# Four passes of a quantised layer in cyclic orders of whole numbers, with the preparations of every part moved to other places

### What does this kernel compute?

```python
def _L2_ffn_ref(x, w_gate, w_up, w_down):
    BLOCK, W_BITS, ACT_BITS = 32, 4, 16
    def act_qdq(x):                       # one scale for the whole tensor
        qmax = 2.0 ** (ACT_BITS - 1) - 1.0
        scale = jnp.maximum(jnp.max(jnp.abs(x)) / qmax, 1e-12)
        return jnp.clip(jnp.round(x / scale), -qmax - 1.0, qmax) * scale
    def fixed_qdq_u16(x):
        scale = 1.0 / 65536.0
        return jnp.clip(jnp.round(x / scale), 0.0, 65535.0) * scale
    def lpbq_dequant(w):                  # a scale per 32 columns
        ...
    x = act_qdq(x)
    up = act_qdq(x @ lpbq_dequant(w_up).T)
    gate = act_qdq(x @ lpbq_dequant(w_gate).T)
    sig = fixed_qdq_u16(jax.nn.sigmoid(gate))
    gate = act_qdq(gate * sig)
    o = act_qdq(gate * up)
    return o @ lpbq_dequant(w_down).T

x = x + _L0_xattn_ref(_layernorm(x), ...)   # part 1a: bias table, attention
x = x + _L0_ffn_ref(_layernorm(x), ...)     # part 1a: attention; part 1b: 4 experts
x = x + _L1_xattn_ref(_layernorm(x), ...)   # part 1b, stage three
x = x + _L1_ffn_ref(_layernorm(x), ...)     # part 1b, stage three
x = x + _L2_xattn_ref(_layernorm(x), ...)   # part 1b, stage three
x = x + _L2_ffn_ref(_layernorm(x), ...)     # part 2
x = x + _L3_xattn_ref(_layernorm(x), ...)   # part 3
x = x + _L3_ffn_ref(_layernorm(x), ...)     # part 3
```

### What does the change do?

- Part 1a: the table of the bias is made by BF16 products of three thirds instead of float32 ones, on loads with a semaphore of their own; half of the weight loads are issued by ScalarE. The weights of part 1b's first stage are loaded at the 16th element of part 1a, into the buffer of the later activation.
- Part 1b: the weights of stage three and of part 2 are loaded at the seventh block; VectorE does one step of their preparation behind each block from the twelfth. The orders of stage three are turned, and each element gets its maximum over features for part 2.
- Part 2: the activation, up, gate and their products stay whole numbers and the scales are carried in columns. The passes follow cyclic orders with three buffers (four for the residual), ScalarE takes some roundings, and every pass is unrolled. Beside pass one VectorE takes steps that prepare part 3.
- Part 3 has no setup; it reads the mask of its rows from DRAM in the form it needs.

```diff
 part 1a, VectorE and TensorE
+            dve.wait_ge(bias_in, 16 * len(bias_loads))
+            then(nc.vector.tensor_copy(bucket_bf, bucket))
+            then(nc.vector.tensor_copy(emb_bf, emb))
+            for part in range(2):
+                for lower in range(part + 1, 3):
+                    at = slice(lower * BUCKETS, (lower + 1) * BUCKETS)
+                    then(nc.vector.tensor_tensor(emb[at, :], emb[at, :], emb_bf[at, :], ALU.subtract))
+                    then(nc.vector.tensor_copy(emb_bf[at, :], emb[at, :]))
...
+            pe.wait_ge(thirds_done, N_THIRDS)
+            for k in range(KEYS):
+                n, j = k // 32, k % 32
+                last = nc.tensor.matmul((xs, xp)[n // 2][:, n % 2, j * HEADS:(j + 1) * HEADS], bucket_bf[:, KEYS - 1 - k:KEYS - 1 - k + TOK],
+                                        emb_bf, start=True, stop=True)
+            last.then_inc(setup_pe, 1)
             pe.wait_ge(weights_in, 16 * len(weight_loads))
             pe.wait_ge(consts_done, N_CONSTS)
-            for k in range(KEYS):
-                n, j = k // 32, k % 32
-                last = nc.tensor.matmul((xs, xp)[n // 2][:, n % 2, j * HEADS:(j + 1) * HEADS], bucket[:, KEYS - 1 - k:KEYS - 1 - k + TOK],
-                                        emb, start=True, stop=True)
-            last.then_inc(setup_pe, 1)
 part 1a, the load queue
             for e in range(BATCH):
+                if e == BATCH // 4:
+                    for dst, src in moe_loads:
+                        sp.dma_start(dst, src).then_inc(moe_in, 16)
...
 part 1b, the load queue and VectorE
             for j in range(BLOCKS + NB - 1):
+                if j == NB:
+                    sp.wait_ge(moe_in, 16 * len(moe_loads) + 64)
+                    for dst, src in weight_loads:
+                        sp.dma_start(dst, src).then_inc(weights_in, 16)
+                    for e in range(NC):
+                        load(e)
...
             def f2(e):
                 after("x2.x", e)
                 yield from norm("f2", e, xn)
+                dve.wait_ge(act_done, ACT_M.value("f2.xT", e))
+                nc.vector.tensor_reduce(xmax[:, e:e + 1], xnT_all[:, e * TOK:(e + 1) * TOK], X_AXIS, ALU.max, apply_absolute_value=True).then_inc(dve_done, DVE_M.did("f2.amax", e))
+                yield
...
+            def beside(name, j):
+                if name == "b.act" and j >= 2 * NB:
+                    next(preparation, None)
 part 2, the orders
+ACT_2A, DVE_2A, PE_2A = "a.int", "a.gate@2 a.scale a.up@1", "a.up a.gate"
+ACT_2B, DVE_2B, PE_2B = "b.round b.sig@1 b.tanh", "b.max@3 b.int b.gated@2 b.clip@1", "b.up"
+ACT_2C, DVE_2C, PE_2C = "c.up0 c.gated0 c.up1 c.int1 c.gated1", "c.product1@1 c.max1@1 c.int0 c.product0 c.max0", "c.up0 c.up1"
+ACT_2D, DVE_2D, PE_2D = "d.round", "d.int d.add@1", "d.down"
 part 2, ScalarE
+            def pass_b(i):
+                s = i % NBUF
+                act.wait_ge(pe_b, PE_LB.value("b.up", i))
+                if i >= NBUF:
+                    act.wait_ge(dve_b, DVE_LB.value("b.gated", i - NBUF))
+                nc.scalar.activation(stage[s][:], acc[i % 2][:].rearrange("p k t -> p (k t)"), ACT.Identity, scale=sc[:, 8:9], bias=round_col[:, 0:1]).then_inc(act_b, ACT_LB.did("b.round", i))
+                yield
+                act.wait_ge(dve_b, DVE_LB.value("b.int", i))
+                nc.scalar.activation(other[s][:], other[s][:], ACT.Tanh, scale=0.5).then_inc(act_b, ACT_LB.did("b.tanh", i))
+                yield
+                act.wait_ge(act_b, ACT_LB.value("b.tanh", i))
+                nc.scalar.activation(other[s][:], other[s][:], ACT.Identity, scale=32768.0, bias=round_col[:, 1:2]).then_inc(act_b, ACT_LB.did("b.sig", i))
+                yield
...
 part 2, VectorE
+            def pass_b(i):
+                s = i % NBUF
+                dve.wait_ge(act_b, ACT_LB.value("b.round", i))
+                nc.vector.tensor_scalar(other[s][:], stage[s][:], ROUND, sc[:, 6:7], ALU.subtract, ALU.mult).then_inc(dve_b, DVE_LB.did("b.int", i))
+                yield
+                dve.wait_ge(act_b, ACT_LB.value("b.sig", i))
+                nc.vector.tensor_scalar(other[s][:], other[s][:], ROUND, 65535.0, ALU.subtract, ALU.min).then_inc(dve_b, DVE_LB.did("b.clip", i))
+                yield
+                dve.wait_ge(dve_b, DVE_LB.value("b.clip", i))
+                nc.vector.scalar_tensor_tensor(hid[i], stage[s][:], ROUND, other[s][:], ALU.subtract, ALU.mult).then_inc(dve_b, DVE_LB.did("b.gated", i))
+                yield
+                dve.wait_ge(dve_b, DVE_LB.value("b.gated", i))
+                nc.vector.tensor_reduce(tmax[:, 0, i:i + 1], hid[i], X_AXIS, ALU.max, apply_absolute_value=True).then_inc(dve_b, DVE_LB.did("b.max", i))
+                yield
...
+            def pass_d(i):
+                s, q = i % NBUF, i % NT2
+                dve.wait_ge(act_d, ACT_LD.value("d.round", i))
+                nc.vector.tensor_scalar(stage[s][:], stage[s][:], ROUND, None, ALU.subtract).then_inc(dve_d, DVE_LD.did("d.int", i))
+                yield
+                dve.wait_ge(pe_d, PE_LD.value("d.down", i))
+                dve.wait_ge(x_loaded[q], 16 * (i // NT2) + 16)
+                nc.vector.scalar_tensor_tensor(xt[q][:].rearrange("p b c -> p (b c)"), acc[i % 2][:, 0, :], sc[:, 13:14], xt[q][:].rearrange("p b c -> p (b c)"),
+                                               ALU.mult, ALU.add).then_inc(dve_d, DVE_LD.did("d.add", i))
+                yield
 part 2, the load queue in pass four
+            for i in range(TILES):
+                sp.wait_ge(dve_d, DVE_LD.value("d.add", i))
+                sp.dma_start(x_mid2[i * SB:(i + 1) * SB, :, :].rearrange("b t c -> t b c"), xt[i % NT2][:]).then_inc(x_stored[i % NT2], 16)
+                if i + NT2 < TILES:
+                    sp.wait_ge(x_stored[i % NT2], 16 * (i // NT2) + 16)
+                    load(i + NT2)
```

More of the change, by code:

```diff
@@ L94, in go_through @@
         next(begun[key])
+        if beside:
+            beside(name, e)
 class Steps:
@@ L250 @@
 """, primed=True)
[L251 to L280, removed]
+ACT_2A = """
+    a.int
+"""
+DVE_2A = """
+    a.gate@2 a.scale a.up@1
+"""
+PE_2A = """
+    a.up a.gate
+"""
+ACT_2B = """
+    b.round b.sig@1 b.tanh
+"""
+DVE_2B = """
+    b.max@3 b.int b.gated@2 b.clip@1
+"""
+PE_2B = """
+    b.up
+"""
+ACT_2C = """
+    c.up0 c.gated0 c.up1 c.int1 c.gated1
+"""
+DVE_2C = """
+    c.product1@1 c.max1@1 c.int0 c.product0 c.max0
+"""
+PE_2C = """
+    c.up0 c.up1
+"""
+ACT_2D = """
+    d.round
+"""
+DVE_2D = """
+    d.int d.add@1
+"""
+PE_2D = """
+    d.down
+"""
 def shape_constants():
@@ L1576, in _ @@
-            assert steps == SETUP_C
+            go_through(DVE_L, dict(b=blocks), beside)
             go_through(DVE_M, dict(x1=x1, f1=f1, x2=x2, f2=f2))
 def part_2(nc, d, shared):
-    xnT_all, ident, ones, x_mid, x_mid2 = (shared[k] for k in ("xnT_all", "ident", "ones", "x_next", "x_mid2"))
+    xnT_all, ident, ones, x_mid, x_mid2, w_rows, wT, xmax, hid0 = (shared[k] for k in (
+        "xnT_all", "ident", "ones", "x_next", "x_mid2", "w_rows", "wT", "xmax", "hid0"))
+    L = shared["late"]
@@ L1596, in part_2 @@
+    PE_LD, DVE_LD, ACT_LD = (Order(text, TILES) for text in (PE_2D, DVE_2D, ACT_2D))
     with ExitStack() as ctx:
@@ L1598, in sb, with ring @@
             return ctx.enter_context(nc.sbuf_tensor(name, shape, dt))
+        def ring(n, name, shape, dt=F32):
+            return [sb(f"{name}{s}", shape, dt) for s in range(n)]
         def sem(name):
             return ctx.enter_context(nc.semaphore(name))
-        w_rows = sb("w_rows", [128, 3, FF2])
-        w_s = sb("w_s", [128, NBLK])
-        w_inv = sb("w_inv", [128, NBLK])
-        wT = sb("wT", [128, 3, FF2])
-        hid = sb("hid", [128, TILES, WIDE])
-        stage = [sb(f"stage{n}", [128, WIDE]) for n in PAIR]
@@ L1609, in part_2 @@
-        other = [sb(f"other{n}", [128, WIDE]) for n in PAIR]
-        xt = [sb(f"xt{n}", [128, SB, DIM]) for n in PAIR]
+        rest = sb("hid", [128, TILES - 1, WIDTH])
+        hid = [hid0[:]] + [rest[:, i, :] for i in range(TILES - 1)]
+        stage = ring(NBUF, "stage", [128, WIDTH])
+        other = ring(NBUF, "other", [128, WIDTH])
+        xt = ring(NT2, "xt", [128, SB, DIM])
         tmax = sb("tmax", [128, 2, TILES])
         col2 = sb("stats2", [128, 8])
-        scale = sb("scale", [128, 5])
@@ new lines, in part_2 @@
+        aux = ctx.enter_context(nc.psum_tensor("aux", [128, BANK], F32))
+        pick_f, b_rows, b_sum, third = other[0][0:L["B_ROWS"], 0:(MOE3 + 1) * TOK], other[1][0:L["B_ROWS"], 0:DIM], other[1][0:L["B_ROWS"], DIM:2 * DIM], other[1][0:L["B_ROWS"], 2 * DIM:2 * DIM + 3]
+        b_part = [other[1][0:L["B_ROWS"], (3 + n) * DIM:(3 + n) * DIM + DIM // 2].bitcast(BF16) for n in range(3)]
+        before, mask_i = other[2][:, 0:128], other[2][0:BATCH, 256:256 + KEYS].bitcast(I32)
```

(126 more changed lines are left out.)

623 lines of the change are left out of this document (264 added, 359 removed).

### Where does the old version spend its time?

The page is one execution under the profiler, slowest core; times in us unless marked ns, Lnnn a source line. Parts: engine busy times, 40 slices in busy tenths (PEclk is TensorE's granted clock), DMA queues, the critical chain, the costliest instruction groups (busy, mean ns, idle before and its releaser), DMA issues. The chain is left out here.

```text
span 3390.2 us, 79261 instructions
## 1 busy us (share of the span) xinstructions
PE 2830.3 (83%) x28170; PEld 2046.0 (60%) x28170; DVE 2746.5 (81%) x7387; ACT 2382.4 (70%) x6529; POOL 839.0 (25%) x1436
## 2 busy tenths in 40 slices
PE   6899999999998499799999949655368888888887
PEld 5666666666666266467777734224356766677766
DVE  2889988998898244599999966887379999999995
ACT  2899999999998255367777720431079999999995
POOL 0233233323332100145555410000022222222221
PEclk9999999999999599799999969777779899998897
DMA  1011111111111111111111100001200000000000
GB/s 44 18 32 34 33 31 32 33 35 31 32 32 29 60 40 43 35 29 34 34 34 34 32 18 0 0 0 37 74 4 14 15 16 14 14 14 14 15 16 8
DMA packets 173529, 90.18 MB, mean 27 GB/s; under 512 B 43971, under 2 KB 169541, under 8 KB 173156
## 3 DMA queue, kind: packets, MB, share of 16 engines
q1 hardware_dynamic: 160612, 72.67, 7.9%
q0 software_dynamic: 4096, 8.40, 0.8%
q10 hardware_dynamic: 8448, 4.20, 0.4%
HBM read 42.86 MB, written 42.34 MB: 25 GB/s over the span
## 5 line engine op out<-in xcount | busy, mean ns | idle before, releaser
L2158 DVE TENSOR_TENSOR th<-tf 128x2048 f32<-128x2048 f32 x256 | 584.2, 2282 | 11.5 <-PE p_rho L2060 7.9
L2005 ACT ACTIVATE th<-th 128x2048 f32<-128x2048 f32 x256 | 488.8, 1910 | 6.6 <-DVE th L2158 6.6
L597 ACT ACTIVATE probf<-probf,colf 128x128 f32<-128x128 f32 x1024 | 314.5, 403 | 0.0
L2060 PE MATMUL p_rho<-th,w_row 128*32 128x128 f32 x8192 | 301.3, 285 | 13.1 <-ACT th L2005 13.1
L567 ACT ACTIVATE prob<-prob,col 128x77 f32<-128x77 f32 x1024 | 270.0, 352 | 4.6 <-DVE col L847 4.6
L2016 ACT ACTIVATE tl<-tf 128x128 f32<-128x128 f32 x832 | 256.8, 390 | 0.0
L1671 PE MATMUL acc<-xnT_all,wT 128*128 x384 | 196.7, 676 | 63.3 <-ACT stage L1711 34.8
L2060 PEld LDWEIGHTS p_rho<-th,w_row 128*32 128x32 f32 x8192 | 229.2, 113 | 28.2 <-ACT th L2005 17.9
L1671 PEld LDWEIGHTS acc<-xnT_all,wT 128*128 128x128 f32 x384 | 82.0, 218 | 175.7 <-issue 169.5
L743 PE MATMUL fp<-ident,probf 128*128 128x128 f32 x1024 | 143.2, 285 | 27.6 <-ACT ygf L604 25.3
L2121 PE MATMUL p_f<-w_exp,xm 128*128 128x128 f32 x1024 | 165.9, 328 | 0.0
(11 more groups left out here) (422 smaller groups left out, 8004.7 us busy)
## 6 DMA issues: line engine op xcount, KB each, us to landing
rows<-zeros SPq DMA_DIRECT2D x64, 256.0 KB, 2.4
cxT<-in_ctxT SPq DMA_DIRECT2D x128, 38.5 KB, 2.0
xb<-rows SPq DMA_DIRECT2D x67, 64.0 KB, 1.8
rows<-yb SPq DMA_DIRECT2D x67, 64.0 KB, 1.6
x<-in_x SPq DMA_DIRECT2D x64, 64.0 KB, 1.8
x_mid<-x SPq DMA_DIRECT2D x64, 64.0 KB, 1.5
z<-x_mid SPq DMA_DIRECT2D x64, 64.0 KB
x_next<-z SPq DMA_DIRECT2D x64, 64.0 KB, 1.5
```

The costliest lines, as they stand in the source:

```text
L597: last = nc.scalar.activation(scores, scores, ACT.Exp, bias=colf[s][:, 16 + HALF * hf + h:17 + HALF * hf + h])
L2005: nc.scalar.activation(b[:], b[:], ACT.Tanh).then_inc(act_done, ACT_L.did(f"t{c}.tanh", e))
L2060: last = nc.tensor.matmul(p_rho[r][ROWS * b:ROWS * (b + 1), 0:TOK], w_row[:, ROWS - 1 - a:2 * ROWS - 1 - a], tanh[:, k, :], start=(a == 0) ...
L2158: nc.vector.tensor_tensor(th[i % NT][:], tf[s][:, n * KT:(n + 1) * KT].unsqueeze(2).to_broadcast([128, KT, TOK]), tf[s][:, FEAT:FEAT + TOK ...
```

### How long did it take before?

| what | us |
|---|---|
| median of 3 runs (3394.35 to 3405.16) | 3394.85 |
| profiled execution, its own time | 3392.01 |
| its span | 3390.2 |
| busy: TensorE, VectorE, ScalarE, GpSimd | 2830.3, 2746.5, 2382.4, 839.0 |
| bias products of part 1a | 14.2 to 47.3 |
| last VectorE work of part 1a; of the experts' blocks | 1151.4; 1393.8 |
| first VectorE work of stage three; its last | 1418.2; 1996.0 |
| pass one, first and last maximum | 2040.0, 2121.6 |
| pass two; three; four begin | 2124.9; 2240.3; 2331.6 |
| last sum of pass four; first work on an element in part 3 | 2420.9; 2462.7 |

### Faster or slower?

Faster: a run takes 5.3% less time than it did.

The kernel after takes 3216.98 us, the median of 4 runs (3214.21 to 3221.58), beside 3397.66 us for the kernel before on the same chip (3394.35 to 3405.16). The ratio is 0.9467, with a 95% interval of 0.9445 to 0.9488. The profiled execution spans 3213.4 us, where before spanned 3390.2: 176.8 us less.

A forecast was written before the change was run, and what follows sets the result against it. It took the kernel as five stages in a row, with one engine waiting needlessly between them and inside the quantised layer. Savings less costs summed to 186 us less, giving 3208 us, range 3178 to 3245.

The forecast's parts named there:

- the sum: Whole kernel: 29+14-4+15+31+32+20+19+38-8, together 186 us less.
- The way to a slower kernel: Stages three and four: cyclic orders and added maxima stall by 3.2 us a batch element, about 3415 us; slower 0.02.
- pass two: Quantised layer: VectorE is the limit, the sigmoid's 15.4 us go to ScalarE, turns stop stalling; 20 us less.
- the five starts: First normalisation 29 us less, expert table 14, setup before stage three 15, quantised layer's first maximum 31, part three 32.
- the masks: Start of part three: it begins 41 us after part two; masks and constants will be ready, 32 us less.
- the start of the experts' blocks: Expert table: waits 19.87 us for weights that will have been loaded long before; 14 us less.
- Pass three: Quantised layer: two of its four roundings go to ScalarE, about 70 us for 89; 19 us less.
- Pass four: Quantised layer: one engine after another, TensorE 61 of 90 us; to take 52 us, 38 less.
- a ring of three buffers: Last pass of the quantised layer: three buffers in turn should keep TensorE fed; 52 us, 38 less.
- The 64 maxima in stage three: Stage three: 64 maxima of about 0.28 us added where VectorE and TensorE are nearly full; 8 us more.
- The burst of loads at the seventh block: Expert blocks: a burst of loads in the load queue may take back 4 us.

### Why was the prediction right, and which of its terms were not?

**The verdict.** The kernel was predicted at 3208 us (3178 to 3245) and took 3217: faster by 5%. In the traces 176.8 us went, where the sum said 186. The main cause of the gain is the time between the stages: the five stretches ahead of a stage fell by 124.0 us together (33.8 at the start, 10.5 ahead of the experts, 15.0 ahead of stage three, 28.7 ahead of pass one, 36.0 ahead of part three). Another 73.4 us came from passes two to four of the quantised layer (22.1, 18.4 and 32.9), and 25.7 us were paid back in part 1a and in the expert blocks. The way to a slower kernel that the prediction named, new orders that stall by 3.2 us an element, did not come: stage three took 577.9 us and 577.8 before.

**What the starts consist of.** With the bias products alone put back to float32, the first normalisation moved from 14.93 to 43.87 us: 28.9 us are the type, and the other 4.8 are that the products start at 9.3 instead of 14.2 us. With the vector work beside the blocks and pass one put back in line, the stretch ahead of stage three grew by 8.3 us, the one ahead of pass one by 6.5 and the turn from pass one to pass two by 4.2: so the moved vector steps are worth about 19 us. The other 76 us of the 124 were not taken apart by a run. The trace of before shows what stood there. Ahead of pass one VectorE did a sweep over 8192 columns of 8.68 us and two of 4.49; ahead of part three it waited 21.03 us for a load of the bias rows and then spent the 16 us from 2446.58 to 2462.73 on the mask:

```profile
2014.49 8.68 DVE L1752 TENSOR_REDUCE stats<-xnT_all 128x1 f32<-128x8192 f32 x1
...
2442.60 0.23 DVE L2235 CAST before_bf<-before 128x128 bf16<-128x128 f32 x1 [21.03 <-DMA b_rows<-in_L_xattn_b]
...
2446.58 2.79 DVE L2254 TENSOR_SCALAR drop<-th 1x1216 bf16<-1x1216 int32 x1
```

None of these stands at those places in the trace after. The prediction had 29, 14, 15, 31 and 32 for the five starts, 121 in all. It counted the masks and not quite all of the wait ahead of part three. It also priced the start of the experts' blocks too high, 14 us for 10.5, as less of the 19.87 us that VectorE waited there was a wait for weights than it assumed. In both kernels TensorE stands idle for some 9 us between its last product of part 1a and its first of part 1b, and no load ends that wait (first line before, second after):

```profile
1159.77 0.56 PE L1357 MATMUL p_ht<-total,ones 128*128 128x4 f32 x2 [8.75 <-PEq L353]
...
1138.45 0.56 PE L1411 MATMUL p_ht<-total,ones 128*128 128x4 f32 x2 [9.09 <-PEq L386]
```

The lines 353 and 386 open the block of part 1a, so this is the turn from one part's programs to the next, which the change leaves as it was. Before, the first weight was not asked for until 1159.74 us, and the wait ended at 1171.43; only these 11.7 us could go. VectorE's wait of 8.10 us in after is this turn and the products behind it.

The weights of the bias products have 128 columns and only 16 columns stream. The record of a weight load took 328 ns in float32, two for each product, and 104 ns in BF16, one for each; the 77 products took 33.0 against 2.3 us. The Trainium skill, "TensorE: Matmul & The Clock Gate", section "Weight-path perf modes — Fast Weight Load (FWL) and DoubleRow", says that the fast weight load is on for 128 weights of a type other than FP32. The two records fit that; no run tells its share from that of the second record.

**Passes two to four.** The prediction held that VectorE bounds pass two and that what goes to ScalarE is saved: 20 us. With the sigmoid's rounding alone put back on VectorE, the pass was 107.6 us instead of 94.2: 13.4 us for 15.3 us of instructions, or 10.6 against the 97.0 us that this pass took in the slowest kernel that has it unchanged. This step is shown. Pass three came as forecast (18.4 for 19), but not by the count given, so this agreement is in part luck: the prediction had two of four roundings leave VectorE, and three of four did (32 instructions of 31.3 us before, 8 of 7.6 after). No run changed this pass by itself. Pass four was to be one engine after another, cured by a ring of three buffers. A run shows that relieving VectorE is not the cause: with the first rounding put back on VectorE, a tile ahead, the pass took 57.8 us, no more than the 59.4 of the kernel after. That leaves the new order with its buffers and its unrolled loop, which no run took apart. Mis-sized was its end: 52 us forecast, 59.4 measured. The last tiles wait for the residual (idle of up to 2.88 us ended by the load of the tile), because one queue stores a tile, waits for the store to land, and only then loads the next, a turn of 3.5 to 3.9 us and once of 5.3, where a tile takes 2.7.

**The term that failed in direction.** The 64 maxima in stage three were put at 8 us more, and cost none that can be told: the stage took 577.86 us with them (578.4 to 581.2 in five further kernels that have them), 577.78 before, and 577.76 with one maximum of 8192 columns in their place. Both engines had looked full, VectorE 458 and TensorE 468 of 480 us. With the maxima VectorE is at 496.36 and TensorE at 504.98 of 520, shares of 95 and 97%, as before to within 1%. Over the whole stage the maxima add only 6.3 us to VectorE's busy time (518.5 us without them, 524.9 with them), though 64 of 0.28 us are 18: their records overlap with those beside them, and three in a row start 0.19 us apart. VectorE was idle for 53 us of the stage with them, which is where they fitted.

**The terms that were too small or missing.** The burst of loads at the seventh block was put at 4 us and the blocks grew by 13.2. Its price is the issue: 39 loads at about 0.41 us hold the queue for 16 us, and the next block's rows behind them are asked for late. Once asked for, they landed in 1.7 us, as the others do (median 1.8). With 21 of the loads issued by ScalarE and the others spread out, the blocks and the stretch ahead of them took 235.4 us where the kernel after needs 245.0, at a DMA share of 0.18 against 0.17, and the kernel 3206.6 us; the 21 also went out earlier, ahead of the blocks. The Trainium skill, "Trainium Kernel Development and Optimization", section "Key Constraints", says that DMAs issued from several engines run on the same 16 DMA engines, and that issuing from several saves only the sequencer's issue time; that run agrees, and here the issue time is what was on the path. Spreading the loads within the one queue gave 8.0 us back in the blocks but no total that can be told from the kernel after (3217.5 us).

The sum also had nothing for the load of the experts' weights at the 16th element of part 1a. One element there takes 22.88 us instead of 16.18, while the queue issues these loads from 340 to 355 us; VectorE waited 7.1 us for a later element's context. Here it is not the issue alone: the queue was free again at 355.2, but a finished element's store, issued behind these loads at 355.96, landed 10.5 us later instead of 1.5, and the load of that context waits for this store. The DMA engines' share was 1.02 from 345 to 355 us. All seven kernels with these loads show it (one element of 21.9 to 24.7 us); no run moved the loads.

**What stays open.** The first elements of part 1a took 4.9 us more from the first normalisation to the first result than before (78.2 against 73.4). But in the six kernels whose instructions are the same there, this stretch took 73.6 to 79.9 us. In the two shortest (73.6 and 75.3) the granted clock from 66 to 76 us was 1.00, in the four others 0.50 to 0.59. So the 4.9 us is not put down to the change. Part 3 was 5.2 us shorter with an unchanged order of elements; as it took 919.9 to 930.5 us in the seven kernels that share it, this is no gain that can be told.

### What carries over to other kernels?

Sum the gaps between stages before you tune inside them: here they held 124 of the 177 us, and much of that was loading and data preparation that could have been done earlier. Price a load that is moved beside running work by how long its issue holds the queue (13.2 us in the expert blocks) and by how long a store or load behind it then takes to land (6.7 us in part 1a), and let an engine that is waiting issue it. Added work on an engine at 95% may be free, as the 64 maxima were, and work taken off an engine may be worth nothing, as the rounding of pass four was.

### What was not expected of the hardware?

A plain load held the queue for 0.23 us (a row) to 0.49 us (a weight) of issue; of two weights loaded in part 1a while the DMA engines' share was 1.02, the first held it for 7.09 us. Float32 products of 16 columns cost 429 ns each and BF16 ones with three times the rows 29 ns. The first elements of part 1a differ by 6.4 us between executions of the same instructions, with a granted clock of 1.00 or of 0.50 to 0.59 in the same 10 us, so a gain below that there needs more than one trace. ScalarE takes 1.48 to 1.65 us for a tile of 128x1536, where VectorE takes 0.95 for a rounding; pass two still gains, as ScalarE is at 72.89 of 94 us.
